# Signals of TensorE in a graph network: one for four tiles and two for seven blocks, in place of one each

**Trace summary.** One profiled execution on the slowest core, in us unless ns is written; L12 is line 12 of the kernel. 1 busy time (PEld: TensorE's weight loads), 2 busy tenths in 40 slices (PEclk: granted clock), 3 DMA queues, 4 the chain that ended last, 5 costly groups with the idle time before them and its releaser, 6 DMA issues.

```text
span 5902.7 us, 79991 instructions
## 1 busy us (share of the span) xinstructions
PE 4775.7 (81%) x20415; PEld 3440.4 (58%) x20415; DVE 3683.9 (62%) x9969; ACT 1418.5 (24%) x3629; POOL 3262.7 (55%) x3256
## 2 busy tenths in 40 slices
PE   5878876777888887888886888887888887777777
PEld 4544432345666664666664666665666665566565
DVE  7998885565666665555554555554555555566665
ACT  1046653213455552111111111111111111011001
POOL 0058871003666664666664666665666664666664
PEclk8999998999999998999998999998999998898888
DMA  1000016312445455444545545445445455444444
GB/s 49 1 1 1 1 21 228 143 62 89 156 160 161 158 161 174 159 157 155 159 158 150 163 158 159 157 155 161 155 157 159 156 159 150 144 142 144 145 140 126
DMA packets 398885, 772.61 MB, mean 131 GB/s; under 512 B 77327, under 2 KB 166113, under 8 KB 398424
## 3 DMA queue, kind: packets, MB, share of 16 engines
q0 software_dynamic: 150720, 386.19, 23.3%
q1 hardware_dynamic: 246824, 380.53, 18.4%
q10 hardware_dynamic: 1008, 1.84, 0.1%
HBM read 652.04 MB, written 115.89 MB: 130 GB/s over the span
## 4 chain that ended last, share of the span: by engine, by line
PE 65%; issue 15%; DVE 10%; another core or an unknown queue 4%; ACT 2%; DVEq 1%; DMA 1%; POOL 0%; SPq 0%; ACTq 0%
PE psum L738 25%; PE psum L761 21%; PE psum L692 5%; PE psum L810 3%; PE psum L843 2%; PE psum L796 2%; DVE arena L1433 2%; DVE arena L1306 2%; PE psum L702 2%; DVE arena L1293 2%; PE psum L705 1%; DVE arena L1241 1%; PE psum L624 1%; PE psum L684 1%
## 5 line engine op out<-in xcount | busy, mean ns | idle before, releaser
L586 POOL DMA_INDIRECT msg<-h_table,g_rel x1880 | 1791.9, 953 | 1080.7 <-issue 436.2
L1433 DVE TENSOR_TENSOR arena<-arena,psum 128x256 f32 x2940 | 1224.4, 416 | 1465.0 <-PE psum L761 1055.5
L761 PE MATMUL psum<-msg,emat 128*128 128x256 f32 x4704 | 1448.9, 405 | 149.6 <-issue 75.8
L761 PEld LDWEIGHTS psum<-msg,emat 128*128 128x128 f32 x4704 | 946.5, 204 | 461.6 <-issue 298.1
L738 PE MATMUL psum<-arena,emat 128*128 128x256 f32 x3200 | 930.2, 411 | 258.5 <-issue 257.6
L1412 DVE TENSOR_SCALAR emat<-iota,node,weight 128x128 f32<-128x128 f32 x2352 | 861.2, 368 | 126.3 <-issue 41.2
L738 PEld LDWEIGHTS psum<-arena,emat 128*128 128x128 f32 x3200 | 643.2, 205 | 422.3 <-issue 330.5
L586 POOL DMA_INDIRECT msg<-h_table,g_src x472 | 457.5, 969 | 723.6 <-PE psum L761 574.7
L568 POOL DMA_INDIRECT placed_rows<-leaving,idx x300 | 439.6, 1465 | 422.5 <-issue 415.9
L586 POOL DMA_INDIRECT hout<-h_table,g_rel x472 | 450.5, 954 | 286.2 <-issue 103.7
L796 PE MATMUL psum<-arena,emat 125*128 125x453 f16 x2000 | 448.0, 358 | 85.9 <-DVE arena L1306 85.9
(11 more groups left out here) (253 smaller groups left out, 5395.7 us busy)
## 6 DMA issues: line engine op xcount, KB each, us to landing
emat<-count_blocks SPq DMA_DIRECT2D x496, 256.0 KB
more_blocks<-count_blocks SPq DMA_DIRECT2D x372, 256.0 KB
count_blocks<-emat SPq DMA_DIRECT2D x200, 256.0 KB
h_table<-hout SPq DMA_DIRECT2D x100, 512.0 KB
msg<-h_table,g_rel POOLq DMA_INDIRECT x1880
arena<-h_table SPq DMA_DIRECT2D x24, 512.0 KB
msg<-h_table,g_src POOLq DMA_INDIRECT x472
hout<-h_table,g_rel POOLq DMA_INDIRECT x472
```

The costliest lines, as they stand in the source:

```text
L586: pool.indirect_dma_start(out=slots[n % RING], out_offset=None, in_=table[:, :], in_offset=bass.IndirectOffsetOnAxis(ap=rows[:, t:t + 1], ...
L761: pe.matmul(agg_ps[n % NPS], emat[:, n % BODY, :], slots[n % RING], start=True, stop=True).then_inc(s_mm, 1)
L1433: dve.tensor_tensor(a, a, agg_ps[n % NPS], ALU.add).then_inc(s_acc, 1)
```

**Old kernel.**

| | before |
|---|---|
| measured time, median of 3 | 5907.94 us |
| profiled execution, its own time | 5904.46 us |
| its span in the profile | 5902.7 us |
| TensorE busy | 4775.7 us (81%) |
| VectorE busy | 3683.9 us (62%) |
| GpSimd busy | 3262.7 us (55%) |
| ScalarE busy | 1418.5 us (24%) |
| chain that ended last: TensorE, "issue", VectorE | 65%, 15%, 10% |
| granted clock of TensorE, mean | 0.918 |

**Reference program.**

```python
# first layer
h = x @ W
norm = deg_inv_sqrt[src] * deg_inv_sqrt[dst]
out = segment_sum(h[src] * norm[:, None], dst, num_segments=N)
x = layernorm(x + out)
# four layers of this
h = einsum('ni,rio->rno', X, W)
msg = h[etype, src] * inv_deg[:, None]
agg = segment_sum(msg, dst, num_segments=N)
out = agg + X @ root + bias
out = elu(layernorm(out) * gamma + beta)
X = out + X
# at the end
x = layernorm(x + X)
```

**Change tried.** TensorE's product of a tile raises `s_mm` only for every fourth tile, and the last product of a block raises `s_used` only for the fourth and the seventh block. Those who waited for a tile now wait for the group of four that it is in: VectorE before the first of four additions in place of before each pair, GpSimd before the first of four gathers, and ScalarE in the first layer. SyncE loads blocks 0 to 3 once the fourth is used, and 4 to 6 once the seventh is. The start value of `s_mm` is gone.

```diff
+    TOLD = 4
+    USED = ((K + 1) // 2 - 1, K - 1)
...
                 def refill(used, j):
                     for c in range(K):
                         h, k = divmod(c, KH)
-                        sp.wait_ge(s_used, used * K + (q * NW * K + c + 1))
+                        if c == 0 or c - 1 in USED:
+                            sp.wait_ge(s_used, used * len(USED) +
+                                       (q * NW * len(USED) + (1 if c == 0 else 2)))
...
-                    if n >= RING:
-                        pool.wait_ge(s_mm, MM0 + n + 1 - RING)
+                    if n >= RING and n % TOLD == 0:
+                        pool.wait_ge(s_mm, (n - RING) // TOLD + 1)
...
-                if r == R - 1:
+                if r == R - 1 and c in USED:
                     mm.then_inc(s_used, 1)
...
-                    pe.matmul(agg_ps[n % NPS], emat[:, n % BODY, :], slots[n % RING],
-                              start=True, stop=True).then_inc(s_mm, 1)
+                    mm = pe.matmul(agg_ps[n % NPS], emat[:, n % BODY, :], slots[n % RING],
+                                   start=True, stop=True)
+                    if n % TOLD == TOLD - 1:
+                        mm.then_inc(s_mm, 1)
...
-            pe.sem_inc(s_mm, MM0)
...
-                            act.wait_ge(s_mm, MM0 + t + 1 - BODY)
+                            act.wait_ge(s_mm, (t - BODY) // TOLD + 1)
...
-                    if n % 2 == 0:
-                        dve.wait_ge(s_mm, MM0 + n + 2)
+                    if n % TOLD == 0:
+                        dve.wait_ge(s_mm, n // TOLD + 1)
...
-                dve.wait_ge(s_used, (n + 1) * K)
+                dve.wait_ge(s_used, (n + 1) * len(USED))
```

More of the change, by code:

```diff
@@ L276, in build_program @@
         agg_ps = [banks[k // 2][:, k % 2 * D:(k % 2 + 1) * D] for k in range(NPS)]
-        assert NT % 2 == 0
+        assert NT % NPS % TOLD == 0 and RING % TOLD == 0 and BODY % TOLD == 0
         xt_ps = banks[0:2]
@@ L365, in build_program @@
         s_out = sem("s_out")
-        MM0 = BODY
         ACC0 = NPS
```

**After the run.** The edit cost 0.85% of the run time.

The changed kernel takes 5954.55 us (median of 10 runs, 5944.16 to 5966.86) against 5905.14 us for the kernel before in the same comparison. The ratio is 1.0085 (95% interval 1.0072 to 1.0098): slower by about 50 us. The forecast was 5690 us.

A forecast was written before the change was run, and what follows sets the result against it. TensorE was taken as nearest to the limit but not full (busy 797.81 of 950 us); 200 us saved at transposes plus a little for ScalarE's copies, about 220 us in all, gave 5690 us, between 5460 and 5920.

The forecast's parts named there:

- a queue of signals that passes about one in a microsecond: TensorE's signals, some 34 a window, queue; with some 12 the lag of 3 us or more shrinks towards 1.5.
- The saving: At the transposes in the five message layers: half of a 4 us stall saved, 2 us in 100 windows, 200 us.
- Its other side: If lag isn't set by signal count, batching adds about 1.5 us per window's wait, 6060 us; chance of slower 0.20.
- its copies: ScalarE's copies wait on the same signals as VectorE; a little saved there, bringing the total to about 220 us.
- The gathers have room: GpSimd gathers up to three tiles later in the message layers; the gathers were said to have room for this.

**Why the prediction was wrong.**

**The cause of the loss: all who wait for TensorE's tiles wait for more of them, and the signals that are saved give back nothing that can be measured.** The forecast was 5690 us, 220 us less than before; the change cost 50 us. With every tile and block signalled again (3815 signals in place of 985) and only the waits left coarse, the kernel took 5916.99 us against 5862.3 for the kernel before in the same comparison, a ratio of 1.0087 (1.0070 to 1.0104); the whole change measures 1.0085. By waiter, on the kernel before: ScalarE's coarse wait alone 1.0038, VectorE's alone 1.0017, GpSimd's alone 1.0017; the blocks' two signals alone 0.9989. The largest is ScalarE's, which acts in the first layer alone, and 38 of the 48 us between the two profiled executions lie in that layer.

**The step that failed: a queue of signals that passes about one in a microsecond.** The prediction saw, rightly, that VectorE hears of a tile microseconds after its modelled end, took it that the signals stand in a queue for their number, and expected the lag to shrink once 34 signals a window became 12. It does not go by their number. With the same waits for four tiles, the mean time from the end of the last product that VectorE waited for to its addition (layers 2 to 5, all additions for which it stood idle more than 0.3 us, worked out from the traces) was 3.3 us in the changed kernel and 3.2 us with all signals sent. With waits for pairs it was 5.5 us with half of the tiles' signals, and 5.7 us in the same comparison with all of them and the blocks' cut; in the kernel before it was 5.2 us. Nor do the signals come at a steady pace. In the very stretch from which the queue was read, the record of semaphores has none of TensorE's between 3621.30 and 3624.18 us and then five within 0.22 us, and with all signals and coarse waits none for 7 us and then nine within 0.4 us. They come together; whether they are held back, or the products end later than the trace models, and by what, stays open. The lag of 3.3 us in place of 5.2 is no gain either: who asks for the fourth tile asks for a later one, and the tile itself is added 6.6 us after its product on the mean in place of 6.0.

**The saving was also too large for its own rows.** The prediction took half of a 4 us stall at each transpose as saved, 2 us in 100 windows or 200 us. But the two groups of waits that it took this from add up to 201.4 us over the whole run, 77 waits of 2.6 us on the mean, so that half of them would have been 100. Some 31 us of them lie in the first layer, where the transposes wait for ScalarE and not for VectorE. Measured, these two waits fell by 31 us and the blocks' by 46, while the tiles' products waited 54 us more for slots of PSUM and the products with the weights 59 us more for ScalarE's copy.

The Trainium skill's page "TensorE: Matmul & The Clock Gate", section "The cost: per-tile semaphore tail", says of tiles that share the array that increments on each one's product serialize, and that a single one on the last saves some 26 ns for each spared. By that figure the 2830 signals taken out here would be worth 74 us, an estimate from the page. The runs with and without them differ by nothing that can be measured (1.0087 and 1.0085, each known to 0.2% or better, some 10 us), so the estimate does not hold for this stream of products. Where fewer signals came with nearly the old waits the kernel gained a little: 0.11% with the blocks' cut alone, 0.27% with those and one signal for two tiles. No run tells whether the signals or the changed waits gave that.

**Its other side was right in direction, for another reason in the main.** It said that if the lag does not go by the number of signals, batching adds 1.5 us to each window's wait, 150 us in all. Measured are 50 us. In layers 2 to 4, where the transposes wait for VectorE, nearly all of it was absorbed: 902, 903 and 901 us became 907, 905 and 908. Most of the loss came in the first layer, for which the prediction has no term of its own.

**The first layer was left out.** The prediction named four-tile waits for VectorE and GpSimd, and ScalarE only for its copies. But in the first layer ScalarE makes the tiles' matrices in 16 slots, and its steps for a window stand at fixed places in that order: the normalisation that the transpose needs comes ahead of the matrix of tile 24 after the window, and the matrix before it waits for the product of tile 7. Told by fours, that can be any tile up to 10, while TensorE comes to the transpose at 11. With ScalarE's wait alone made coarse the transposes of the first layer waited 88.8 us in place of 68.3, and the layer took 917 us in place of 897; 13 of these 20 us are more idle time of TensorE, and 7 more busy time, at a mean granted clock of 0.908 in place of 0.920. With ScalarE's wait alone made fine again in the kernel with all coarse waits, the ratio went from 1.0087 to 1.0054.

**"The gathers have room" held for the gathers, not for the time.** In the changed kernel 99 of 100 gathers of the first layer from the 40th tile on were issued 16.9 us or more ahead of their products (17.8 us before). Still GpSimd's coarse wait alone cost 0.17%. In its profiled execution, the slowest of ten, the first layer took 917 us, with 11 us more idle time of TensorE than before and a mean granted clock of 0.904. By what path the later gathers cost it, the runs don't tell. VectorE's lag behind a pair, 5.8 us there in place of 5.2, explains nothing: it was 5.7 us with the blocks' signals alone cut, where the kernel lost no time.

**What to carry to other kernels.**

Before signals are thinned out, see whether their sending lies on the path: here, with the waits the same, some three quarters of them went without a gain that could be measured, and each waiter paid for the coarser news. In these runs a waiter whose wait also fixes the place of other work in its order, as ScalarE's did, paid most, so look at what stands behind a wait and not only at the slot that it guards. If news is made coarser all the same, keep it no coarser than what the busiest waiter already took: with pairs, for which VectorE waited before, this kernel came out at 0.9973.

**What was not expected of the hardware.**

TensorE's signals come late by the modelled ends of its products, whether they are few or many, and, where many are sent, in bunches. In the kernel before, the mean lag was 5.2 us where VectorE stood idle for it in layers 2 to 5, and in the changed kernel a transpose that ended at 3631.55 us was heard of at 3636.45, though TensorE had stood idle since 3634.57. From 2050 to 5850 us of the kernel before, 37% of the recorded raises of `s_mm` come within 0.2 us of the one before, though no two tiles' products end within 0.4 us of each other. (The record misses some: it has 2590 of 2940 raises.)

The same record has something that might bear on it: in that stretch 49% of the recorded raises of `s_mm` lie within 60 ns of a recorded landing of a DMA, against 19% of moments drawn at random and 24% of VectorE's raises of `s_acc`; in the changed kernel it is 42% of the raises of `s_mm`, with all signals and coarse waits 36%. That TensorE's signals wait for something that a landing sets free is no more than a guess; no run was made that takes the gathers away.
